# A transformer layer with a mixture of experts on one core: two weight loads placed behind a store of rows

## The chip, the cores and the metric

The kernel runs on one core of a Trainium2 chip. The time is the device time of one execution in microseconds, from runs on the chip. The core's engines are named as in the profile: PE (TensorE; PEld is its weight load), DVE (VectorE), ACT (ScalarE), POOL (GpSimd) and SP (SyncE, which here only issues DMAs). Each engine works off its own list of instructions in order; semaphores tie the lists together.

## The reference

Eight batches of 256 tokens with 256 features pass through a gated cross attention and then through a mixture of eight experts, of which each token uses two:

```python
x = x + tanh(g_xattn[0]) * xattn(layernorm(x), ctx_1024, Wq, Wk, Wv, Wo)
x = x + tanh(g_ffn[0]) * ffn(layernorm(x), gate_w, gate_up_proj, down_proj)

def ffn(x, gate_w, gate_up_proj, down_proj):       # 2048 tokens
    probs = softmax(x @ gate_w.T)
    w, idx = top_k(probs, 2)
    combine = zeros((T, 8)).at[arange(T)[:, None], idx].add(w / sum(w))
    for gup, dn, ce in zip(gate_up_proj, down_proj, combine.T):
        g, u = split(x @ gup.T, 2)                 # 1024 each
        acc = acc + ce[:, None] * (silu(g) * u @ dn.T)
    return acc
```

`xattn` has 16 query heads and 4 key heads of 16 features, 120 context tokens and rotary positions.

## The kernel before

The kernel has two stages in one program. The **first stage** goes through the eight batches, one per turn: scores, softmax, attention output, the sum with x (the semaphore `x2_ready` counts the batches), the second layer norm, and the choice of two experts per token. The batches form five sets (`SETS`: batches 0 and 1, 2 and 3, 4 and 5, 6, 7). Set by set, every token gets a place in a list that is sorted by expert (`ranks`, `slots`, `mark_places`, `invert`, `add_places`), and the finished rows of the set, with their gate weights and the two numbers of the layer norm, are stored to a scratch tensor in HBM, `rows_scratch` (`store_rows`, line 377).

The **second stage** takes the sorted list in blocks of 128 rows. For each block POOL gathers the rows from `rows_scratch` (line 509), ACT scales them (line 725), PE turns them (`transpose_x`, line 1008), multiplies them with the expert's weights (`expand`, line 1062, and `contract`, line 1084), and POOL adds the result to the output by an indirect DMA (line 567). All products are made of a high and a low part of each operand: ACT copies a piece of weights to its high part (line 671), POOL subtracts to get the low part (line 416, for expert 0 in quarters at line 422), and DVE does the same for the rows (`x_low`, line 1348).

Blocks 0 and 1 (`LEAD`) are begun early: both belong to expert 0 and take only tokens of batches 0 to 3, the sets 0 and 1. POOL gathers them in `gather_lead`, once three things are there: the list of their tokens (`lead_ready`, made by DVE in line 1457), the filler rows, and both stores of the sets 0 and 1 (`lead_rows_out`). In POOL's list this call stands between the first quarter and the other three of the last weight piece of expert 0:

```python
split_low_first(2, 0, 1)
gather_lead()
split_low_first(2, 1, 4)
```

Block 2 is gathered after the stores of all the other sets; with block 3 begins the plain course of the loop.

Weights come in pieces of 1 MB, three per expert: pieces 0 to 2 are those of expert 0, pieces 3 to 5 those of expert 1. They go through one buffer, `wraw`, with a place for each of the three. SP loads them by `load_piece(q)`, which for expert 1 and later waits until POOL has made the low part of the piece that lay there before (`w_lo`).

The order of SP's list is written by hand. Pieces 0 to 2 are loaded at the start. Then SP goes through the batches b = 0 to 7: at the turn of b it stores the rows of a set if one is due (set 1 at b = 5), waits for `x2_ready`, and stores the sum of batch b to the output (line 386). The first two pieces of expert 1 are issued in these turns by line 353 in `load_piece`. All DMAs that SP issues share one hardware queue.

On DVE the lines that matter here are 1457 (the list for blocks 0 and 1), 1305 (`mark_slots`, both operands in SBUF), 1237 to 1267 (the two best experts and the sum of a batch), 1220 (`normalise_o`, which PE's attention output of the same batch, line 928, waits for), 1250 (the start of `choose`, both operands in SBUF) and 1348 (`x_low`). On POOL line 491 (`mark_places`) makes the marks for the sorting.

Of the kernel before, what the change touches and what calls it, by code (L numbers as in the profile page):

```python
# [101 lines left out]
def build_program(nc, x_d, xT_d, ctx_d, kvw_d, wq_d, wo_d, woT_d, gu_d, dn_d, const_d, out_d):  # L102
    rows_d = nc.dram_tensor("rows_scratch", (T + P, XW), F32, kind="Internal").ap()
    ctx = ExitStack()
    with ctx:
# [225 lines left out]
        def load_xT(eng, g):  # L331
            eng.dma_start(xT_all[:, :, SPAN * g:SPAN * (g + 1)], xT_d[:, :, SPAN * g:SPAN * (g + 1)])\
               .then_inc(xT_in[g], 16)

        def load_x(eng, b):
            eng.dma_start(x[:, TB * b:TB * b + TB, :], x_v[:, TB * b:TB * b + TB, :]).then_inc(x_in[b], 16)

        @block.sync
        def _(sp):
            sp.dma_start(kvw[:, :], kvw_d).then_inc(wkv_in, 16)  # L340
            sp.dma_start(heads[:, :], wq_d).then_inc(wq_in, 16)
            load_xT(sp, 0)
            load_x(sp, 0)
            load_x(sp, 1)
            load_xT(sp, 1)

            def load_piece(q):

                e, p = divmod(q, 3)
                if e >= 1:  # L350
                    sp.wait_ge(w_lo, q - 2)
                src = gu_d[e][:, p * PIECE:(p + 1) * PIECE] if p < 2 else dn_d[e]
                sp.dma_start(wraw[:, p * PIECE:(p + 1) * PIECE], src).then_inc(w_in[p], 16)

            load_x(sp, 2)
            load_x(sp, 3)
            sp.dma_start(const[:, EARLY_CONST:NCONST], const_d[:, EARLY_CONST:NCONST]).then_inc(masks_in, 16)
            load_piece(0)
            load_xT(sp, 2)
            load_x(sp, 4)  # L360
            load_piece(1)
            load_x(sp, 5)
            load_xT(sp, 3)
            load_piece(2)
            load_x(sp, 6)
            load_x(sp, 7)
            sp.dma_start(out_d[0:P, :], x_d[T:T + P, 0:D]).then_inc(zero_out, 16)
            sp.dma_start(rows_d[0:P, :], x_d[T:T + P, :]).then_inc(rows_filler, 16)
            out_v = out_d[P:P + T, :].rearrange("(t p) d -> p t d", p=P)
            rows_v = rows_d[P:P + T, :].rearrange("(t p) d -> p t d", p=P)  # L370

            def store_rows(g):

                a, z = TB * SETS[g][0], TB * (SETS[g][-1] + 1)
                sp.wait_ge(row_ready, g + 1)
                sp.wait_ge(rstd2_ready, z if g < NS - 2 else 2 * B)
                sp.dma_start(rows_v[:, a:z, :], x[:, a:z, :]).then_inc(lead_rows_out if g <= LEAD_SET else rows_out, 16)

            for b in range(B):
                if b - 2 in ENDS:  # L380
                    store_rows(ENDS[b - 2])
                if b == B - 1:
                    store_rows(NS - 2)
                    store_rows(NS - 1)
                sp.wait_ge(x2_ready, b + 1)
                sp.dma_start(out_v[:, TB * b:TB * b + TB, :], x[:, TB * b:TB * b + TB, 0:D]).then_inc(out_init, 16)
                if 3 <= b <= 4:
                    load_piece(b)
            sp.wait_ge(x_loaded[0], 32)
            for q in range(5, 3 * E):  # L390
                load_piece(q)
            sp.wait_ge(out_init, 16 * B)
            sp.wait_ge(zero_out, 16)
            sp.wait_ge(all_landed, 1)
            sp.wait_ge(loads_ended, 1)
# [1264 lines left out]
```

## Time and profile before

| | us |
|---|---|
| median of 3 runs | 433.31 (431.94 to 433.75) |
| the profiled execution | 430.82 |
| its span | 428.8 |
| PE busy in the span | 398.6 (93%) |
| POOL, DVE, ACT busy | 251.3, 213.2, 207.0 |
| mean granted clock of TensorE | 0.981 of full speed |

The span runs from the first to the last instruction of the program that the profile shows; 2.0 us of the execution lie outside it. The profile counts an instruction as busy while it runs, waits for a port included. A row of a timeline gives the start in us from the span's start, the time from the first start to the last end of what it holds, and in brackets how long the engine stood idle before and for what. A row of stretches gives the stretch, its length, the busy time (and count) of PE, PEld, DVE, ACT and POOL in it, TensorE's granted clock, the DMA engines' busy share and GB/s. The clock is 1.00 at 2.4 GHz and 0.50 at 1.2 GHz.

### The profile page before, as it was taken

What the parts mean: (1) busy time and instruction counts of PE and PEld (TensorE: products, weight loads), DVE (VectorE), ACT (ScalarE), POOL (GpSimd) and SP (SyncE); (2) the same over time, 40 slices, a digit from 0 to 9 for tenths busy, and PEclk for the clock granted to TensorE, in tenths of its full rate; (3) what the DMA queues carried; (4) which work ended last, traced back from release to release, by engine and by line L of the source; (5) the groups of instructions that cost most, each with busy time, mean ns of one, the idle gap of its engine ahead of it and who ended that gap; (6) DMA issues with size and microseconds to landing.
All of it is one profiled execution on the core that took longest, in us unless ns stands there. A gap on an engine that the chain in (4) does not pass through costs nothing.

```text
span 428.8 us, 10531 instructions
## 1 busy us (share of the span) xinstructions
PE 398.6 (93%) x2483; PEld 335.3 (78%) x2484; DVE 213.2 (50%) x582; ACT 207.0 (48%) x452; POOL 251.3 (59%) x247
## 2 busy tenths in 40 slices
PE   6977779789899999999999999999999999999982
PEld 6644447467688888888888888888888888888872
DVE  2555898799353344444433543443344434434441
ACT  1559786546633364256327523573336435723220
POOL 3105678694596459539935963399326953992113
PEclk9998998899899999999999999999999999999998
DMA  8970016404346316414441551145411731122112
GB/s 272 401 304 25 26 53 225 152 21 128 136 134 212 50 26 203 141 25 108 155 130 25 191 152 25 25 122 166 106 25 25 221 123 26 24 33 33 14 15 32
DMA packets 19439, 46.19 MB, mean 108 GB/s; under 512 B 2304, under 2 KB 13696, under 8 KB 16320
## 3 DMA queue, kind: packets, MB, share of 16 engines
q1 hardware_dynamic: 11632, 35.18, 23.7%
q0 software_dynamic: 6528, 9.09, 12.0%
q10 hardware_dynamic: 1248, 1.57, 1.0%
q8 instruction: 12, 0.20, 0.2%
q14 instruction: 19, 0.16, 0.1%
HBM read 37.10 MB, written 9.00 MB: 108 GB/s over the span
## 4 chain that ended last, share of the span: by engine, by line
PE 72%; POOL 5%; DMA 4%; issue 2%; ACT 1%; DVE 1%; POOLq 0%; DVEq 0%
PE att L1084 21%; PE sc L1062 21%; PE qbank L1062 10%; PE misc L1062 10%; PE pT L1072 6%; DMA rows_scratch<-x 3%; POOL dn L491 2%; PE att L1008 2%; ACT gu L682 1%; DMA out<-xT_all,index_out 1%; POOL dn L422 1%; DMA xT_all<-rows_scratch,index_in 1%; POOL xT_all L509 1%; POOL route L469 0%; POOL out L567 0%
## 5 line engine op out<-in xcount | busy, mean ns | idle before, releaser
L567 POOL DMA_INDIRECT out<-xT_all,index_out x34 | 54.6, 1605 | 110.5 <-DVE xT_all L1378 101.3
L1084 PE MATMUL att<-dn,hT 128*128 x816 | 113.7, 289 | 1.5 <-DVE xT_all L1378 1.5
L1084 PEld LDWEIGHTS att<-dn,hT 128*128 128x128 f32 x816 | 101.5, 190 | 1.7 <-issue 1.7
L1062 PE MATMUL sc<-gu,xT 128*128 x408 | 102.1, 399 | 0.0
L1062 PEld LDWEIGHTS sc<-gu,xT 128*128 128x128 f32 x408 | 74.2, 188 | 14.7
L1062 PE MATMUL misc<-gu,xT 128*128 x204 | 81.2, 398 | 2.3 <-DVE xT L1348 1.1
L1062 PE MATMUL qbank<-gu,xT 128*128 x204 | 81.0, 397 | 0.0
L416 POOL TENSOR_TENSOR gu<-wraw,gu 128x2048 f32 (+1 forms) x14 | 64.5, 4623 | 1.6 <-issue 1.5
L1355 DVE TENSOR_TENSOR xT_all<-xT_all,sc 128x512 f32<-128x512 f32 x34 | 23.4, 688 | 84.1 <-ACT xT_all L766 84.1
L766 ACT ACTIVATE xT_all<-misc 128x512 f32<-128x512 f32 x34 | 20.3, 597 | 71.2 <-PE qbank L1062 71.2
L1355 DVE TENSOR_TENSOR xT_all<-xT_all,qbank 128x512 f32<-128x512 f32 x34 | 23.4, 687 | 58.8 <-ACT xT_all L766 58.8
L1062 PEld LDWEIGHTS misc<-gu,xT 128*128 128x128 f32 x204 | 39.0, 191 | 10.5 <-issue 1.9
L1359 DVE TENSOR_TENSOR hT<-pT,hT 128x512 fp32r<-128x512 f32 x68 | 46.5, 684 | 0.0
L766 ACT ACTIVATE xT_all<-sc 128x512 f32<-128x512 f32 x34 | 20.2, 595 | 52.1 <-PE sc L1062 52.1
L1062 PEld LDWEIGHTS qbank<-gu,xT 128*128 128x128 f32 x204 | 39.0, 191 | 7.2
L1072 PE MATMUL pT<-const,xT_all 128*128 128x128 f32 x272 | 40.8, 272 | 0.4 <-DVE xT_all L1355 0.3
L770 ACT ACTIVATE hT<-pT 128x512 fp32r<-128x512 f32 x68 | 40.3, 592 | 1.2 <-PE pT L1072 1.2
L1072 PEld LDWEIGHTS pT<-const,xT_all 128*128 128x128 f32 x272 | 33.5, 140 | 9.3 <-DVE xT_all L1355 0.9
L509 POOL DMA_INDIRECT xT_all<-rows_scratch,index_in x32 | 31.8, 995 | 13.5 <-issue 8.9
L671 ACT ACTIVATE gu<-wraw 128x2048 f32 (+1 forms) x16 | 30.7, 1919 | 9.9 <-PE att L1084 7.5
L416 POOL TENSOR_TENSOR dn<-wraw,dn 128x2048 f32 (+1 forms) x7 | 32.2, 4604 | 0.0
L682 ACT ACTIVATE gu<-sc,shift,rs 128x120 f32<-128x120 f32 x64 | 27.9, 459 | 5.2 <-DVE shift L1212 5.2
(202 smaller groups left out, 470.4 us busy)
## 6 DMA issues: line engine op xcount, KB each, us to landing
wraw<-in_gu SPq DMA_DIRECT2D x16, 1024.0 KB, 5.6
wraw<-in_dn SPq DMA_DIRECT2D x8, 1024.0 KB, 5.1
x<-in_x SPq DMA_DIRECT2D x8, 266.0 KB, 12.4
xT_all<-in_xT SPq DMA_DIRECT2D x4, 512.0 KB, 12.1
out<-x SPq DMA_DIRECT2D x8, 256.0 KB, 2.9
rows_scratch<-x SPq DMA_DIRECT2D x3, 532.0 KB, 3.6
out<-xT_all,index_out POOLq DMA_INDIRECT x34, 3.9
rows_scratch<-x SPq DMA_DIRECT2D x2, 266.0 KB, 4.4
```

The lines of the kernel that those rows point to most:

```text
L416: nc.gpsimd.tensor_tensor(piece_of(where, 1, p), wraw[:, p * PIECE:(p + 1) * PIECE], piece_of(where, 0, p), ALU.subtract).then_inc(w_lo, 1)
L509: nc.gpsimd.indirect_dma_start(out=xg[:, q, :], out_offset=None, in_=rows_d[0:P + ready, :], in_offset=bass.IndirectOffsetOnAxis(ap=index, ...
L567: nc.gpsimd.indirect_dma_start(out=out_d, out_offset=bass.IndirectOffsetOnAxis(ap=index, axis=0), in_=y[:, r, :], in_offset=None, compute_ ...
L671: nc.scalar.activation(piece_of(where, 0, p), wraw[:, p * PIECE:(p + 1) * PIECE], ACT.Copy).then_inc(w_hi, 1)
L682: ins = nc.scalar.activation(probs[:, b % 2, j, hh, :], score_ps(j, hh), ACT.Exp, bias=shift[:, hh // PAIR, j, hh % PAIR:hh % PAIR + 1], s ...
L766: nc.scalar.activation(silu[:, hf, :], bank[2 * hf][:, :], ACT.Silu).then_inc(silu_made, 1)
L770: nc.scalar.activation(hT[:, hf, 0, :], bank[4 + hf][:, :], ACT.Copy).then_inc(hT_hi, 1)
L1062: mm = nc.tensor.matmul(bank[2 * hf + n][:, :], xT[:, par, xp, k, :], gu_part(where, wp, k * 2 * I + col, HALF), start=(k == 0 and xp == 0 ...
L1072: mm = nc.tensor.transpose(bank[4 + hf][:, j * P:(j + 1) * P], h[:, hf, j * P:(j + 1) * P], ident)
L1084: mm = nc.tensor.matmul(bank[6][:, 0:D], hT[:, hf, hp, j * P:(j + 1) * P], dn_part(where, wp, (hf * JH + j) * D, D), start=(hf == 0 and j ...
L1355: V.tensor_tensor(h[:, hf, :], silu[:, hf, :], bank[2 * hf + 1][:, :], ALU.mult).then_inc(h_made, 1)
L1359: V.tensor_tensor(hT[:, hf, 1, :], bank[4 + hf][:, :], hT[:, hf, 0, :], ALU.subtract)\
```

## The change

Two pieces of weights, 3 and 4, are the first two of expert 1. Before, SP issued them in the turns of batches 3 and 4, right behind the output of that batch. Now it issues them in the turns of batches 5 and 6. The turn of batch 5 begins with the store of set 1, so both pieces now stand behind that store. Nothing else differs.

```diff
                 sp.wait_ge(x2_ready, b + 1)
                 sp.dma_start(out_v[:, TB * b:TB * b + TB, :], x[:, TB * b:TB * b + TB, 0:D]).then_inc(out_init, 16)
-                if 3 <= b <= 4:
-                    load_piece(b)
+                if 5 <= b <= 6:
+                    load_piece(b - 2)
             sp.wait_ge(x_loaded[0], 32)
             for q in range(5, 3 * E):
                 load_piece(q)
```

SP's list around the place, with what each row waits for; `rows_scratch<-x` is the store of a set's rows (128x4x266 for two batches), `out<-x` the output of a batch, `wraw<-in_gu` a piece of weights, and + marks what the changed kernel has, - what the one before had:

```order
 L386 DMA out<-x 128x2x256 [waits x2_ready] x3
 L377 DMA rows_scratch<-x 128x4x266 [waits rstd2_ready,row_ready]
+L386 DMA out<-x 128x2x256 [waits x2_ready] x2
+L377 DMA rows_scratch<-x 128x4x266 [waits rstd2_ready,row_ready]
 L386 DMA out<-x 128x2x256 [waits x2_ready]
 L353 DMA wraw<-in_gu 128x2048 [waits w_lo]
 L386 DMA out<-x 128x2x256 [waits x2_ready]
 L353 DMA wraw<-in_gu 128x2048 [waits w_lo]
-L377 DMA rows_scratch<-x 128x4x266 [waits rstd2_ready,row_ready]
-L386 DMA out<-x 128x2x256 [waits x2_ready] x2
 L377 DMA rows_scratch<-x 128x4x266 [waits rstd2_ready,row_ready]
```

The store of batches 2 and 3, and the outputs of batches 4 and 5 up to it, move ahead of the two pieces.

POOL's list is the same in both kernels. These rows of it wait for that store or stand behind the wait (`dn<-wraw,dn` are the quarters of the last weight piece, `xT_all<-rows_scratch,token_lead` the gathers of blocks 0 and 1):

```order
L469 TENSOR_TENSOR route<-route,odds 128x64 [waits row_ready,odds_ready,chosen_ready]
L473 TENSOR_TENSOR x<-route 128x4x8 [waits pool_step]
L491 TENSOR_SCALAR hT<-const,slot_f,value 128x128 x4
L422 TENSOR_TENSOR dn<-wraw,dn 128x512 [waits w_hi]
L509 DMA xT_all<-rows_scratch,token_lead 128x266 [waits lead_rows_out,lead_ready,rows_filler]
L509 DMA xT_all<-rows_scratch,token_lead 128x266
L422 TENSOR_TENSOR dn<-wraw,dn 128x512 [waits w_hi]
L422 TENSOR_TENSOR dn<-wraw,dn 128x512 x2
L431 TENSOR_SCALAR vareps<-mv 128x4 [waits w_lo_first,moments2]
```

Nothing moved here; the rows show what is queued behind the gather's wait on POOL.

## Rows read from the trace of the kernel before

**Rows 1.** Busy time of a stretch, from block 2 to the end.

```profile
110.11:428.80 318.69, 308.98 (x1886) 272.64 (x1886) 134.16 (x299) 138.64 (x245) 192.49 (x155) 0.99 0.34 90
```

**Rows 2.** Chain of waits, 68 to 112: start, length, what.

```profile
73.75 6.28 DMA rows_scratch<-x
...
81.04 1.25 POOL xT_all L509
82.30 0.30 issue
...
84.00 3.74 POOL dn L422 x3
```

**Rows 3.** SP in order of time, 60 to 86.

```profile
68.88 0.35 SPq L353 DMA_DIRECT2D wraw<-in_gu  x1
...
71.34 0.47 SPq L353 DMA_DIRECT2D wraw<-in_gu  x1
...
76.60 8.45 SPq L386 DMA_DIRECT2D out<-x  x2
```

**Rows 4.** DMA issues: how often, KB, median us to landing.

```profile
rows_scratch<-x SPq DMA_DIRECT2D x3, 532.0 KB, 3.6
```

**Rows 5.** Line 509, gathers: ns min/median/max; us to landing.

```profile
L509 POOL DMA_INDIRECT xT_all<-rows_scratch,index_in x32: 971/991/1119, 106.5 to 384.9; - x32
...
DMA to landing us min/median/max: 2.8/2.9/5.2
```

**Rows 6.** DVE in order of time, 77.9 to 86.

```profile
77.92 0.22 DVE L1457 SCALAR_TENSOR_TENSOR token_lead<-area,const 128x2 int32<-128x2 f32 x1
...
81.77 1.38 DVE L1305 TENSOR_TENSOR dn<-const,slot_f 128x552 fp32r<-128x552 f32 x2
83.57 0.25 DVE L1237 MAX8 top<-att 128x8 f32<-128x8 f32 x2 [0.42 <-PE att L928]
...
83.96 0.68 DVE L1267 TENSOR_TENSOR x<-att,x 128x512 f32<-128x512 f32 x1
85.30 0.42 DVE L1220 TENSOR_TENSOR oT<-misc,rdenT 128x256 f32<-128x256 f32 x1 [0.65 <-PE misc L917]
85.64 2.15 DVE L1250 TENSOR_TENSOR ties<-ties,const 128x32 f32<-128x32 f32 x1
```

**Rows 7.** PE in order of time, 81 to 112.

```profile
85.14 0.44 PE L1008 MATMUL pT<-const,xT_all 128*128 128x128 f32 x2
...
87.24 0.49 PE L1062 MATMUL misc<-gu,xT 128*128 x1 [0.30 <-issue]
...
89.50 0.50 PE L1062 MATMUL misc<-gu,xT 128*128 x1 [1.09 <-DVE xT L1348]
...
110.11 0.44 PE L1008 MATMUL att<-const,xT_all 128*128 128x128 f32 x2 [0.91 <-ACT xT_all L725]
111.49 0.50 PE L1062 MATMUL misc<-gu,xT 128*128 x1 [0.95 <-ACT xT L732]
```

**Rows 8.** POOL in order of time, three operations in 44 to 78.

```profile
44.02 1.27 POOL L422 TENSOR_TENSOR gu<-wraw,gu 128x512 fp32r<-128x512 f32 x1
...
71.66 1.48 POOL L491 TENSOR_SCALAR dn<-const,slot_f,value 128x128 fp32r<-128x128 f32 x1
...
76.79 1.27 POOL L422 TENSOR_TENSOR dn<-wraw,dn 128x512 fp32r<-128x512 f32 x1
```

**Rows 9.** DVE in order of time, two operations in 44 to 73.

```profile
44.65 0.67 DVE L1212 TENSOR_TENSOR shift<-negmax,rs 128x8 f32<-128x8 f32 x1
...
71.83 0.72 DVE L1305 TENSOR_TENSOR dn<-const,slot_f 128x552 fp32r<-128x552 f32 x1
```

**Rows 10.** ACT in order of time, 80 to 91.

```profile
84.14 0.60 ACT L725 ACTIVATE xT_all<-xT_all 128x256 f32<-128x256 f32 x1 [1.95 <-DMA xT_all<-rows_scratch,token_lead]
```

**Rows 11.** Two stretches around block 2's start, columns as in rows 1.

```profile
108.90:111.50 2.60, 0.74 (x11) 0.35 (x7) 0.89 (x3) 1.62 (x4) 0.18 (x1) 1.00 0.33 80
112.50:115.30 2.80, 2.80 (x8) 2.19 (x7) 0.70 (x2) 1.03 (x4) 1.96 (x5) 0.50 0.49 200
```

## The prediction

> **What bounds the kernel now.** I first cut the span where the loop over row blocks begins. From 110.11 us to the end PE is busy 308.98 of 318.69 us [rows 1]; every step there waits only for PE itself, and the list of PE's waits between 112 and 417 us is empty. So no transfer in the loop matters, and this change touches none there. What it can do is to let the loop begin earlier: a microsecond won before the first matmul of block 2 (111.49 us, [rows 7]) is a microsecond of the whole, and nothing later gives it back.
>
> Then I read the chain of waits in the stretch that the moved loads fall into [rows 2]. The store of the rows of batches 2 and 3 is issued at 73.75 and takes 6.28 us, to 80.03. POOL stands at its gather of the first 128 rows (line 509) for it, starts at 81.04, gathers a second time, and from 84.00 to 87.74 splits the last three quarters of a weight piece (line 422). From there POOL's work runs without a gap of note into the last rows' store and the gather of block 2, whose landing ends PE's wait before 110.11 [rows 7]. The reader is to see that the slow store lies at the head of this chain.
>
> Why it is slow stands in SP's queue [rows 3]: a 1 MB piece issued at 68.88, another at 71.34, then the store on the same queue. Of the three stores of this size the median is 3.6 us [rows 4]; this one takes 6.28.
>
> **What the change removes.** The two pieces go behind the outputs of batches 5 and 6. The store itself is issued at the same time, since it waits for POOL's share-out of batches 2 and 3. Alone it lands at 73.75 + 3.6 = 77.35, so 2.7 us earlier. That is not what POOL gains, because the gather has two more conditions. POOL is busy with the first quarter of line 422 until 76.79 + 1.27 = 78.06 [rows 8], and DVE ends the list of row numbers (line 1457) at 77.92 + 0.22 = 78.14 [rows 6]. The list is what comes last now. Before, POOL needed 81.04 - 80.03 = 1.01 us from the landing to the gather; I take the same after the list, 79.15. The gathers thus begin 1.9 us earlier.
>
> **Where a part of it is lost.** The two gathers took 2.96 us (81.04 to 84.00), with 0.30 between them [rows 2]; the 32 later ones take 0.99 each, at most 1.12 [rows 5], so two of these would be 2.3. So POOL comes to line 422 between 79.15 + 2.3 = 81.45 and 79.15 + 2.96 = 82.1, where it was 84.00. Exactly there DVE has two operations of line 1305, from 81.77 to 83.15 [rows 6], both of whose operands lie in SBUF, as do those of line 422. Such pairs hinder one another in this trace, in both directions:
> - POOL behind DVE: the operation of line 491 that began at 71.66 took 1.48 us and ended 0.59 us after the second line 1305 [rows 8 and 9]; it did not get in between the two.
> - DVE behind POOL: the tiny line 1212 took 0.67 us, to 45.32, beside a quarter of line 422 that ended at 45.29 [rows 8 and 9]; line 1250 took 2.15 us, from 85.64 to 87.79, that is to the end of POOL's three quarters (87.74), past a border between two of them at about 86.5.
>
> I take it that DVE comes first with both its operations, because the later end of 81.45 to 82.1 is nearer to what the two lead gathers really took, and that POOL follows as at 71.66. Then POOL begins at about 83.0 and ends its 3.74 us at 86.75 instead of 87.74: **1.0 us earlier**. The bounds of this term: POOL unhindered from 81.45 would end 2.6 us earlier; with DVE shut out meanwhile, see the second rival.
>
> **What follows from 1.0 us.** Line 1250 starts at 85.64 as before and is let in at 86.75, so it ends 1.0 us earlier too, and with it the low halves of the first rows, for which PE waits 1.09 us (before 89.50, [rows 7]). PE's first four matmuls (from 87.24) don't move; the rest moves by 1.0, which still lies inside the 1.09. So POOL, DVE and, through them, ACT and PE all move by the same 1.0 us from 89.5 on; what joins later (ranks, share-outs, the last store, the gather of block 2, the tables) moves as a whole. The waits at its end, 0.91 and 0.95 us before 110.11 and 111.49 [rows 7], stay. Next late is again the last store with the gather of block 2.
>
> **What the change adds.** Piece 3 is now issued right behind the output of batch 5, at 76.60 + 0.4 = 77.0, and runs beside the two gathers. Gathers land after 2.8 to 5.2 us, 2.9 in the median [rows 5]. At 79.15 the first lands between 82.0 and 84.35. ACT took these rows at 84.14, as soon as they had landed [rows 10], and PE turned them at 85.14 [rows 7], right behind its matmuls for batch 7, which don't move; a landing at 84.35 costs 0.2 us at most, one at 82.0 nothing. I take 0. Piece 4 goes out at about 85.1; both pieces land before 93, and ACT turns to them only once PE is at work on block 1, so their delay is free; SP's next load waits for a gather in any case. SP's waits for the piece buffers were met by 68.88 and 71.34 [rows 3], long before the new places. The outputs of batches 4 and 5 that move ahead are waited for only by the first scatter, in the loop. Instructions are neither added nor removed.
>
> **Sum.** The profiled execution takes 430.82 us, of which 428.8 is span. 1.0 less is 429.8 for an execution like it. The median of the three runs is 433.31, 2.5 above the profiled one; I set the same 1.0 against it: **432.3**.
>
> **A rule against the trace.** Line 1250 shows DVE shut out over a border between two POOL instructions. The Trainium skill (SBUF — State Buffer, section "Who interferes with whom") has it that a DVE instruction with two SBUF inputs and a GpSimd instruction that reads SBUF exclude each other, and that the first to issue holds the port for one whole instruction, the other until that is finished. By that rule line 1250 would have run at 86.5; the trace does not agree by 1.2 us there, while it agrees at 45.29. By that rule, were POOL first at 81.5, the two engines would take turns, and three quarters and two of line 1305 would end at 81.5 + 3.74 + 1.38 = 86.6: the sum stays within 0.1 us, and only the second rival falls away.
>
> **The rivals.**
> - *More than 1.0, and the clock with it.* If POOL begins its quarters unhindered (82.0 to 85.7, or between DVE's two operations), it gains 1.2 to 2.0 us, and line 1250 finds no POOL at 85.64. Then PE has less to wait before 111.49. After 108.90 to 111.50, in which PE was busy 0.74 of 2.60 us, its clock was 0.50, so 1.2 GHz, all through 112.50 to 115.30 [rows 11]; of these 2.80 us half, 1.4, are lost. If the waits shrink, the clock may stay at 2.4 GHz. For: the gathers may be as short as all the others. Against: line 1305 stands in the way in most alignments. Time: 433.31 less 1.2 to 3.4 = 429.9 to 432.1.
> - *Slower: DVE shut out.* If POOL's second quarter begins before about 81.7 and DVE is then shut out to the end, as line 1250 was, line 1305 runs from 85.2 to 86.6 instead of 81.77 to 83.15. Lines 1237 to 1267 take 1.07 us (83.57 to 84.64), so line 1220 comes at 87.7 instead of 85.30, and PE's attention output and its first matmuls 2.4 us later, at 89.6. The rest follows 1.17 us behind, at 90.8 instead of 89.50: 1.3 us late. Of these the wait of 0.91 before 110.11 covers most, and 0.4 remains. PE stands idle for over 2 us more at 85 to 88 as well; a second stretch at 1.2 GHz there costs another 1.4. Time: 433.7 to 435.1. It decides at 81.7, within my bounds for POOL's arrival, but at their early end.
> - *No change.* The store lands sooner, but the list, the gathers beside piece 3 and line 1305 use it all up. POOL would have to reach line 422's second quarter behind both line 1305 and a slow gather, at 83.5 or later. Or the store stays slow, when the output of batch 4 ahead of it is the cause. Time: 432.9 to 433.5.
>
> **How the numbers follow.** Forecast 0.42, more than 1.0 0.30, shut out 0.12, no change 0.16. A measurement of this kernel can hardly tell less than 0.5%, 2.2 us, from no change, so the border is at 431.1. Below lie most of the second case and those of the forecast in which the clock falls in with it: 0.30. Above 435.5 lies the worst of the shut-out case with the scatter of the runs (431.94 to 433.75): 0.07. Within: 0.63. The range goes from 429.9, the best end of the second case, to 434.3, into the shut-out case.
>
> **What would show it.** The store issued at about 73.75 should land after 3.4 to 3.9 us; the first gather should begin at 78.9 to 79.3; line 1305 should still take 0.73 each and POOL's next quarter begin or be drawn out behind it, ending three quarters at about 86.75; line 1250 should end with it; PE's wait before its fifth expert matmul should be near 0.1; the loop's first matmul at 110.5. I am wrong if the gather's first rows land behind 84.5, if line 1305 is the one drawn out, or if the clock's stretches differ between the two traces: each such stretch is worth more than the change itself.

## The result, and the profile after

The changed kernel took **434.02 us** (median of 20 runs, 430.68 to 437.1) where the kernel before took 432.12 beside it (20 runs): a ratio of **1.0044, interval [1.0023, 1.0066]**. It is slower by some 1.9 us; the forecast had been 1.0 faster. The time lies inside the range, and in the span of the second rival, "Slower: DVE shut out" (433.7 to 435.1). In a later comparison the same kernel came to 1.0024 [0.9998, 1.0049], an interval that just takes in 1. So the loss is some 1 to 2 us.

The profiled execution took 434.79, of which 432.7 is span (430.82 and 428.8 before). The engines' busy time on the page, where PE had 398.6 before:

```profile
PE 404.8 (94%) x2483; PEld 340.8 (79%) x2484; DVE 215.4 (50%) x582; ACT 206.8 (48%) x452; POOL 251.6 (58%) x247
```

PE does the same matmuls in 6.2 us more, since its clock was lower in this execution (0.958 of full speed in the mean, 0.981 before). That sum is no measure of the loss: in the second profile of the same kernel, below, it was 398.0. The loop over row blocks, from block 2's first matmul on, answers to [rows 1]:

```profile
115.71:432.70 316.99, 307.43 (x1884) 271.39 (x1884) 133.03 (x297) 137.04 (x243) 192.32 (x154) 0.99 0.34 88
```

Before, the same stretch was 428.8 - 111.49 = 317.31 long. The loop is as it was; it begins 4.22 us later. So the loss lies ahead of it. Not all of the 4.22 belongs to the change: DVE's line 1457, the list that ends ahead of the lead gathers, already comes 1.74 us later, at 79.66 for 77.92 [rows 6]. I take this as chance, as the start of the list differs by 1.3 to 2.8 us between two profiles of one kernel (table below). The first stage of this execution ran at a clock of 0.72 in 60 to 72 us (0.86 before), while in the second profile of the same kernel it was 1.00 there and the list came at 78.28. I therefore count from the list on: before, block 2's first matmul came 111.49 - 77.92 = 33.57 us behind it; now it comes 115.71 - 79.66 = 36.05 behind it. In this pair of profiles **2.5 us were lost between the two.**

The store first. DMA issues of the stretch 70 to 95 us (answers to [rows 4]), and POOL in order of time (answers to [rows 2]):

```profile
rows_scratch<-x SPq DMA_DIRECT2D x1, 532.0 KB, 3.7
```

```profile
77.75 1.28 POOL L422 TENSOR_TENSOR dn<-wraw,dn 128x512 fp32r<-128x512 f32 x1
80.85 1.25 POOL L509 DMA_INDIRECT xT_all<-rows_scratch,token_lead  x1 [1.82 <-DVE token_lead L1457]
82.40 0.97 POOL L509 DMA_INDIRECT xT_all<-rows_scratch,token_lead  x1 [0.30 <-issue]
83.38 3.74 POOL L422 TENSOR_TENSOR dn<-wraw,dn 128x512 fp32r<-128x512 f32 x3
```

The store takes 3.7 us in place of 6.28, and POOL's releaser is now the list, as forecast. The two gathers take 83.38 - 80.85 = 2.53 us, where they took 2.96. Less the 1.74, POOL comes to its three quarters at 81.64 on the time scale of before: inside the forecast's bounds of 81.45 to 82.1, and just under the 81.7 at which the second rival decides. Now DVE at that moment (answers to [rows 6]):

```profile
82.84 0.22 DVE L1296 TENSOR_REDUCE slot_i<-route 128x8 int32<-128x64 f32 x1
83.09 4.06 DVE L1298 TENSOR_SCALAR slot_i<-slot_i 128x8 int32<-128x8 int32 x1
87.19 0.17 DVE L1299 CAST slot_f<-slot_i 128x16 f32<-128x16 int32 x1
87.40 1.38 DVE L1305 TENSOR_TENSOR dn<-const,slot_f 128x552 fp32r<-128x552 f32 x2
88.69 0.24 DVE L1237 MAX8 top<-att 128x8 f32<-128x8 f32 x2
...
89.07 0.68 DVE L1267 TENSOR_TENSOR x<-att,x 128x512 f32<-128x512 f32 x1
89.67 0.41 DVE L1220 TENSOR_TENSOR oT<-misc,rdenT 128x256 f32<-128x256 f32 x1
90.00 0.18 DVE L1250 TENSOR_TENSOR ties<-ties,const 128x32 f32<-128x32 f32 x1
```

This is the row to read. Line 1298, an operation on 8 numbers per partition, takes 4.06 us, from 83.09 to 87.15. POOL's three quarters run from 83.38 to 87.12. Before, the same line took 0.17:

```profile
81.35 0.17 DVE L1298 TENSOR_SCALAR slot_i<-slot_i 128x8 int32<-128x8 int32 x1
```

DVE began it beside POOL's second gather and did not finish before all three quarters were done. Alone it would have ended at 83.26, 0.12 us ahead of the quarters. But the gather, which ran to 83.37, held it (experiment 4 shows the gather's part by itself), and the first quarter began 0.01 us behind the gather. Everything behind it on DVE is late, down to line 1220, which PE's attention output of the last batch waits for. Line 1250, which had taken 2.15, is free (0.18). PE in order of time (answers to [rows 7]):

```profile
86.71 0.44 PE L1008 MATMUL pT<-const,xT_all 128*128 128x128 f32 x2
90.14 2.13 PE L928 MATMUL att<-wo,oT 128*128 128x264 f32 x4 [3.00 <-DVE oT L1220]
...
91.69 1.00 PE L1062 MATMUL misc<-gu,xT 128*128 x1
92.49 0.63 PE L1062 MATMUL qbank<-gu,xT 128*128 x1
...
113.79 0.43 PE L1008 MATMUL att<-const,xT_all 128*128 128x128 f32 x2
115.71 0.50 PE L1062 MATMUL misc<-gu,xT 128*128 x1 [1.48 <-issue]
```

PE waits 3.00 us for line 1220, and its first expert matmuls then take 0.63 each; at full clock such a matmul takes 0.39 (below). The clock of 82 to 98, ahead in the changed kernel and behind it in the kernel before:

```profile
82.00:98.00 16.00, 12.46 (x62) 8.77 (x61) 14.60 (x50) 5.65 (x15) 14.29 (x20) 0.68 0.42 144
```

```profile
82.00:98.00 16.00, 14.16 (x94) 9.34 (x93) 14.11 (x53) 7.02 (x17) 14.75 (x20) 0.91 0.12 34
```

PE is busy 1.7 us less, and the clock falls from 0.91 to 0.68 of full speed. The wait of 0.91 ahead of line 1008 [rows 7] is gone, since PE is now later than the transfers. The chain of waits says the same:

```profile
83.09 4.07 DVE slot_i L1298
...
87.43 0.62 issue
88.05 0.73 DVE dn L1305
89.07 0.68 DVE x L1267
89.75 0.34 DVE oT L1220
90.14 2.13 PE att L928 x4
```

At the head of the late part there is no longer a store, but one small DVE operation.

### The profile page after: what moved, and what is told of

Same layout as the page of the kernel before. It is cut to its first block, busy times and chain, and to the rows that moved or that the text cites. A ratio compares the mean times of both kernels' runs of the same rounds, so it can differ in the third digit from the quotient of the medians.

```text
span 432.7 us, 10531 instructions
## 1 busy us (share of the span) xinstructions
PE 404.8 (94%) x2483; PEld 340.8 (79%) x2484; DVE 215.4 (50%) x582; ACT 206.8 (48%) x452; POOL 251.6 (58%) x247
## 3 DMA queue, kind: packets, MB, share of 16 engines
q10 hardware_dynamic: 1248, 1.57, 1.0%
## 4 chain that ended last, share of the span: by engine, by line
PE 77%; DVE 5%; issue 1%; DMA 1%; ACT 1%; POOL 0%; DVEq 0%; POOLq 0%
PE sc L1062 22%; PE att L1084 22%; PE misc L1062 11%; PE qbank L1062 11%; PE pT L1072 6%; PE att L1008 2%; DMA out<-xT_all,index_out 1%; PE att L928 1%; DVE slot_i L1298 1%; DVE dn L1305 1%; ACT gu L682 1%; PE att L974 1%; POOL out L567 0%; PE misc L904 0%; PE misc L913 0%
```

## The experiments

The theory: POOL's quarters, run one behind the other, keep DVE's line 1298 out until the last has ended; PE's wait for line 1220, and the low clock behind it, turn that into time. The rivals: piece 3, now beside the gathers, costs the time; or the earlier store costs nothing and gains nothing, and the loss is chance.

As the first stage differs by chance from profile to profile, I give for each kernel the distance from the start of line 1457 to block 2's first matmul, beside the measured ratio to the kernel before. Two profiles of one kernel differ in this distance by 0.3 to 2.0 us, and the kernel before has one profile only, so a single row ranks nothing.

| kernel | line 1457 | block 2 | distance, us | ratio | interval |
|---|---|---|---|---|---|
| before | 77.92 | 111.49 | 33.57 | 1 | |
| changed | 79.66 | 115.71 | 36.05 | 1.0044 | 1.0023 to 1.0066 |
| changed, again | 78.28 | 113.84 | 35.56 | 1.0024 | 0.9998 to 1.0049 |
| both pieces at batch 6 | 78.22 | 114.93 | 36.71 | 1.0014 | 0.9988 to 1.004 |
| the same, again | 81.05 | 115.80 | 34.75 | 1.0048 | 1.0023 to 1.0073 |
| POOL pauses between quarters | 79.23 | 114.06 | 34.83 | 1.000 | 0.998 to 1.002 |
| PE kept busy | 78.30 | 112.31 | 34.01 | 1.0003 | 0.9981 to 1.0026 |
| last quarter later | 79.30 | 113.34 | 34.04 | 0.9988 | 0.9961 to 1.0015 |
| line 1305 first | 77.43 | 110.37 | 32.94 | 0.9978 | 0.9958 to 0.9997 |
| the same, again | 79.36 | 112.61 | 33.25 | 0.9984 | 0.996 to 1.0008 |
| slots first | 79.29 | 112.48 | 33.19 | 0.9955 | 0.9929 to 0.9982 |
| the same, again | 80.56 | 112.83 | 32.27 | 0.9998 | 0.9969 to 1.0026 |
| before, no quarters | 78.54 | 109.98 | 31.44 | 0.995 | 0.9929 to 0.997 |
| changed, no quarters | 78.19 | 109.75 | 31.56 | 0.994 | 0.992 to 0.996 |

**1. The order that the prediction had assumed.** POOL waits for both operations of line 1305 before it begins the quarters.

```diff
-                    split_low_first(2, 1, 4)
+                    pool.wait_ge(upto_ready, 6); split_low_first(2, 1, 4)
```

> The changed kernel, in which POOL also waits, ahead of the last three quarters of line 422, until DVE has done line 1305 for batch 5. The theory (POOL's quarters shut DVE out at lines 1298 and 1305, and that delays the attention output of batch 7 by about 2.5 us): line 1298 takes 0.17 to 0.3 us instead of 4.06, line 1220 of batch 7 comes about 2 us earlier than in the changed kernel, POOL's quarters end near 87 us, line 1250 is held up to their end as in the kernel before, and the time is 0.5 to 1.5 us below the kernel before, a ratio of 0.997 to 0.999. The rival (pieces 3 and 4 in their new place disturb the gathers): no gain over the changed kernel, a ratio near 1.004.

Measured: 0.9978 [0.9958, 0.9997]. DVE in order of time, and POOL and PE:

```profile
80.87 0.28 DVE L1298 TENSOR_SCALAR slot_i<-slot_i 128x8 int32<-128x8 int32 x1
81.40 1.38 DVE L1305 TENSOR_TENSOR dn<-const,slot_f 128x552 fp32r<-128x552 f32 x2
85.76 0.87 DVE L1250 TENSOR_TENSOR ties<-ties,const 128x32 f32<-128x32 f32 x1
```

```profile
80.18 0.97 POOL L509 DMA_INDIRECT xT_all<-rows_scratch,token_lead  x1 [0.30 <-issue]
82.86 3.72 POOL L422 TENSOR_TENSOR dn<-wraw,dn 128x512 fp32r<-128x512 f32 x3 [1.71 <-DVE dn L1305]
```

```profile
108.99 0.44 PE L1008 MATMUL att<-const,xT_all 128*128 128x128 f32 x2 [0.93 <-ACT xT_all L725]
110.37 0.71 PE L1062 MATMUL misc<-gu,xT 128*128 x1 [0.95 <-ACT xT L732]
```

POOL gives up 1.71 us and the whole gains: with this one wait the change is worth 0.22%, 0.95 us. The interval goes from 0.1 to 1.8 us, so that it meets the forecast's 1.0 this closely is in part luck; run again (under number 7) it came to 0.16%, 0.7 us, with 1 inside the interval. In both traces POOL's quarters end at 87.07 on the time scale of before, 0.67 us earlier than the 87.74 there, where the forecast had 86.75; it begins them 0.3 later than forecast. The two waits at the end are 0.93 and 0.95, as they were [rows 7]. So under its own assumption the forecast's sum has the right sign and about the right size, and the assumption is what fell. Both pieces stand in their new place here too, and nothing is lost.

**2. A pause behind each quarter.** POOL waits for the end of every quarter before it issues the next, so the quarters no longer follow without a gap.

```diff
-                    split_low_first(2, 1, 4)
+                    [(split_low_first(2, n, n + 1), pool.wait_ge(w_lo_first, 9 + n)) for n in (1, 2, 3)]
```

> The changed kernel, in which POOL waits for the end of each of the three quarters before it begins the next. The theory with exclusion per instruction: DVE is let in at the first pause, so line 1298 ends at the end of the first of the three quarters, about 1.3 us after its start instead of 4.06, lines 1305 and the remaining quarters take turns, and the ratio is 0.998 to 1.001. If DVE needs POOL to be idle for longer than such a pause, line 1298 still takes about 4 us and the ratio stays near 1.004. The rival of the disturbed gathers expects 1.004 as well.

Measured: 1.000 [0.998, 1.002].

```profile
82.67 1.62 DVE L1298 TENSOR_SCALAR slot_i<-slot_i 128x8 int32<-128x8 int32 x1
84.54 3.40 DVE L1305 TENSOR_TENSOR dn<-const,slot_f 128x552 fp32r<-128x552 f32 x2
```

```profile
82.97 4.38 POOL L422 TENSOR_TENSOR dn<-wraw,dn 128x512 fp32r<-128x512 f32 x3
```

Line 1298 ends at 84.29, with the first quarter (84.26), not with the third: 1.62 us in place of 4.06. The second quarter begins 0.07 us behind the end of the first. Then the engines take turns, and line 1305 takes 3.40 in place of 1.38. That the quarters came one right behind the other is what had kept DVE out past the first. PE still waited 2.45 us for line 1220, so only a part came back.

**3 and 4. Without the three quarters, in the order of before and of after.**

```diff
-                    split_low_first(2, 1, 4)
+                    pool.sem_inc(w_lo_first, 3)
```

The kernels leave out the low part of three quarters of that weight piece; a line not shown here sets it to zero at the start.

> The kernel before without the last three quarters of line 422: the low part of that part of one weight piece is left out and stays zero. The theory: line 1250 takes 0.2 to 0.3 us instead of 2.15, POOL is 3.7 us earlier after the gathers, and the time falls by 1.0 to 2.0 us, a ratio of 0.995 to 0.998. The rival of the disturbed gathers says nothing of this kernel beyond a small gain.

> The changed kernel without the last three quarters of line 422: the low part of that part of one weight piece is left out and stays zero. The theory: without the quarters the earlier gather does no harm, so the changed order is as fast as the order of before without quarters or faster by up to 1 us; a ratio of 0.993 to 0.998. The rival of the disturbed gathers: the changed order loses its 1.9 us here too, against the order of before without quarters.

Measured: 0.995 [0.9929, 0.997] and 0.994 [0.992, 0.996]. In the first the store still took 6.9 us, in the second 4.1, and the distances are the same within 0.1 us. Without the quarters the earlier store is worth nothing that these runs can tell: ahead of block 2 PE then waits 1.48 and 1.57 us for something that the trace does not name, and not for a gather. And the quarters cost 0.5% in the order of before but 1.0% in the changed one (0.8% by the second comparison). The loss of the change is what the same three quarters cost more in their new place.

Experiment 4 also shows line 1298 beside the gather alone: it begins at 81.62 and takes 0.28 us, to 81.90, where the second gather ends too.

**5. Both pieces in the turn of batch 6**, so that no piece runs beside the first gather.

```diff
-                if 5 <= b <= 6:
-                    load_piece(b - 2)
+                if b == 6:
+                    load_piece(3); load_piece(4)
```

> The changed kernel with both pieces issued in the turn of batch 6, so that no load runs beside the first gather. The theory (POOL's quarters shut DVE out): as the changed kernel, a ratio of 1.003 to 1.006, with line 1298 again over 3.5 us. The rival (piece 3 beside the gather is the cause): the loss is gone, a ratio of 0.997 to 1.000, with the first gather landing after 2.9 to 3.1 us instead of 4.14.

Measured: 1.0014 [0.9988, 1.004], which alone decides nothing. But in its trace the lead gathers land after 2.8 and 3.1 us (2.9 and 4.1 in the changed kernel), and line 1298 still reads

```profile
81.66 4.04 DVE L1298 TENSOR_SCALAR slot_i<-slot_i 128x8 int32<-128x8 int32 x1
```

I ran it again beside the changed kernel:

> The changed kernel as it stands, timed beside the other three. Theory (DVE's line 1298 is shut out by the three quarters of line 422, and PE's wait for oT costs it the clock): 1.004 of the kernel before again, between 1.002 and 1.007, line 1298 about 4 us, PE's wait for oT about 3 us. Rival (the loss of the first comparison was chance): 1.000 or below with the same trace.

> Both pieces issued in the turn of batch 6, so that the first gather has no piece beside it. Theory: the same time as the changed kernel in this comparison, within 0.2 per cent, since line 1298 is shut out alike. Rival (piece 3 beside the first gather costs the time): at least 0.3 per cent below the changed kernel, at the time of the kernel before or under it.

Measured: 1.0024 for the changed kernel, and 1.0048 [1.0023, 1.0073] for this one. It is no faster, and in experiments 1 and 4, where both pieces stand as in the changed kernel, the loss is gone. So piece 3 beside the gather is not the cause. The second profile of the changed kernel shows the same collision at another time of the first stage:

```profile
81.71 4.05 DVE L1298 TENSOR_SCALAR slot_i<-slot_i 128x8 int32<-128x8 int32 x1
```

```profile
84.44 0.41 PE L1008 MATMUL pT<-const,xT_all 128*128 128x128 f32 x2 [0.50 <-ACT xT_all L725]
88.74 2.13 PE L928 MATMUL att<-wo,oT 128*128 128x264 f32 x4 [3.89 <-DVE oT L1220]
90.33 0.96 PE L1062 MATMUL misc<-gu,xT 128*128 x1
```

Here PE did wait 0.50 us for the gathered rows, but behind that it stood another 3.89 us for line 1220, so the gathered rows did not set the time.

**6. The last quarter behind the share-outs.** Two quarters behind line 1305, the third where POOL is done with the last set.

```diff
-                    split_low_first(2, 1, 4)
-                    pool.wait_ge(w_lo_first, 3 * (PIECE // CHUNK))
-                    pool.sem_inc(w_lo, 1)
+                    pool.wait_ge(upto_ready, 6); split_low_first(2, 1, 3)
...
-            share_out(NS - 1)
+            share_out(NS - 1); split_low_first(2, 3, 4); pool.wait_ge(w_lo_first, 12); pool.sem_inc(w_lo, 1)
```

> The changed kernel, in which POOL waits for line 1305 of batch 5, then makes two quarters, and the last quarter only behind the last share-out. The theory: line 1298 and 1305 undisturbed, line 1250 takes 0.2 to 0.4 us, POOL is 1.3 us earlier than with all three quarters in place, and the ratio lies between that kernel's 0.998 and the 0.994 of the one without quarters: 0.994 to 0.997. If the last quarter then shuts DVE out in the sorting of the last sets, or PE waits for it in the contraction of block 0, the ratio is 0.998 or more.

Measured: 0.9988 [0.9961, 1.0015], no better than number 1.

```profile
100.11 1.35 POOL L422 TENSOR_TENSOR dn<-wraw,dn 128x512 fp32r<-128x512 f32 x1
```

```profile
99.73 2.06 DVE L1321 TENSOR_SCALAR hT<-const,slot_f,value 128x128 fp32r<-128x128 f32 x4
```

```profile
102.59 0.64 PE L974 MATMUL att<-dn,hT 128*128 128x138 f32 x4 [1.37 <-DVE dn L1305]
```

Line 1250 is down to 0.25 us, but the quarter now meets line 1321, the marks of the last batch on DVE: its four operations take 2.06 us in place of 1.11, since the third is held until the quarter ends at 101.46. Line 1305, right behind, takes its usual 0.72 but starts late, and PE waits 1.37 us for it (0.40 in the changed kernel). The collision moved; it did not go.

**7. Only line 1298 first.** POOL waits for the slots, and then races line 1305.

```diff
-                    split_low_first(2, 1, 4)
+                    pool.wait_ge(slot_ready, 3); split_low_first(2, 1, 4)
```

> The changed kernel, in which POOL waits ahead of the three quarters only until DVE has ended line 1299, so that line 1305 and the next quarter are ready at about the same time. What the prediction took for granted is put to the test: DVE comes first with both lines 1305 (0.73 us each) and POOL's quarter is drawn out to 2.7 us, the ratio 0.998 to 1.000. If instead POOL gets in behind the first line 1305 and keeps the port, the second one takes 3 to 4.5 us and the ratio is 1.001 to 1.004.

> POOL waits for line 1298's third slots before the three quarters. Theory: line 1298 under 0.3 us, and some 0.8 per cent below the changed kernel, 0.993 to 0.998 of the kernel before. Rival (the first gain was chance, and the quarters' collision with line 1305 gives it back): within 0.2 per cent of the kernel before.

> POOL waits for both operations of line 1305 before the three quarters. Theory: 0.996 to 0.9995 of the kernel before, as the order that the prediction had assumed gives, near to the kernel in which POOL waits for the slots alone. Rival: as long as the kernel before, within 0.1 per cent, or longer.

Measured: 0.9955 [0.9929, 0.9982], and again 0.9998 [0.9969, 1.0026]; number 1 beside the latter 0.9984 [0.996, 1.0008]. Both versions end below the changed kernel of the same comparison (431.07 and 430.67 for 433.0). Against the kernel before the gain is 0 to 0.5%, and of four intervals two leave out 1. The two can't be told apart. The first time of this kernel lies below both cases that had been expected for it, and the second one where the rival had it, so its gain over the kernel before is not shown. What the trace of this one shows:

```profile
82.72 0.29 DVE L1298 TENSOR_SCALAR slot_i<-slot_i 128x8 int32<-128x8 int32 x1
83.26 2.45 DVE L1305 TENSOR_TENSOR dn<-const,slot_f 128x552 fp32r<-128x552 f32 x2
```

```profile
83.31 4.76 POOL L422 TENSOR_TENSOR dn<-wraw,dn 128x512 fp32r<-128x512 f32 x3 [0.29 <-DVE slot_f L1299]
```

With line 1305 just ahead of POOL, the engines took turns: line 1305 took 0.73 and 1.80, the quarters 1.81, 1.77 and 1.27; in the second profile they take 2.45 and 4.75 together. Neither did DVE run both operations first, as the forecast had it, nor was it shut out to the end.

**8. PE kept busy while it waits.** Twenty matmuls on ones, whose result nobody reads, behind the turning of block 0 (the profile lists them as 40).

```diff
-                    transpose_x(0)
+                    transpose_x(0); pe.wait_ge(lead_ready, 1); warm_up(20)
```

> The changed kernel with 20 matmuls of 128x128 ones (the result is overwritten) in PE's list between the turning of block 0's rows and the attention output of batch 7, where PE stood idle for 3.0 us. What it tells is how much of the loss is the clock: DVE is shut out as before (line 1298 about 4 us). If the 1.2 GHz stretch that followed the idle time makes up most of the loss, the ratio falls from 1.004 to between 0.999 and 1.002; if the wait itself is the loss, it stays at 1.003 to 1.006.

Measured: 1.0003 [0.9981, 1.0026].

```profile
82.00:98.00 16.00, 15.72 (x131) 12.67 (x131) 14.59 (x49) 6.56 (x16) 14.09 (x21) 1.00 0.30 98
```

```profile
84.18 4.63 PE L867 MATMUL qbank<-ones 128*128 128x128 f32 x40
88.79 1.16 PE L928 MATMUL att<-wo,oT 128*128 128x264 f32 x4
...
90.56 0.40 PE L1062 MATMUL qbank<-gu,xT 128*128 x1
90.79 0.39 PE L1062 MATMUL misc<-gu,xT 128*128 x1
```

Line 1298 takes 4.07 us here too, and PE's attention output begins at 88.79, as in the second profile of the changed kernel (88.74), with the list at the same time (78.30 and 78.28). But the clock is 1.00 in place of 0.79, line 928 takes 1.16 for 2.13, the expert matmuls 0.39 for 0.63, and block 2 begins 1.5 us earlier (112.31 for 113.84). So in these two traces 1.5 us hang on the clock behind PE's wait. In times, 1.0003 lies clear of neither result of the changed kernel (the intervals overlap), so that size rests on the traces.

## Why the prediction was right and wrong

- **The time lies inside the range, but not for the forecast's reason.** The forecast of 432.3 had the wrong sign; the range reached up to 434.3 to take in a part of the second rival.
- **The store: right.** Forecast 3.4 to 3.9 us, measured 3.7. Of the 2.6 us that it lands sooner hardly anything reaches the end, even without the quarters (experiments 3 and 4).
- **The list binds next, and the gathers begin at 79.15: right.** On the time scale of before it is 80.85 - 1.74 = 79.11.
- **POOL reaches the quarters between 81.45 and 82.1: right**, at 81.64. The end I leaned to was wrong. I took "what the two lead gathers really took", 2.96, over the 2.3 of the later ones; 2.53 it was. In every other trace the second gather takes 0.97 us; before, where it began beside line 1305, it took 1.40. I had taken a duration that may have held the very collision that the move takes away. That line 1305 made it longer is not shown: in experiment 3 the first gather ran beside both operations of line 1305 and took 1.25 us, as everywhere.
- **"I take it that DVE comes first with both its operations": this is the step that failed.** I had looked at line 1305 alone, since both its operands lie in SBUF, and not at the operation ahead of it. Line 1298 reads one operand only, but was hindered all the same, and it was the one that POOL met: on the time scale of before it starts at 81.35, is held by the gather, and the quarters follow at 81.64. It cost DVE 4.06 - 0.17 = 3.9 us, and PE 3.00 us of waiting. Where line 1305 is made to come first, 0.95 and 0.7 us are won in two comparisons (the interval of the second takes in 1), near to the 1.0 of the rest of the sum.
- **"Slower: DVE shut out" came true**, with another line in the place of 1305. It had line 1220 at 87.7; on that scale it comes at 89.67 - 1.74 = 87.93. It had PE idle over 2 us (3.00) and a second stretch at 1.2 GHz (the matmuls of 0.63). Its price, 0.4 to 1.8 above 433.31, fits the measured 1 to 2 us. What was off was its chance, 0.12. Its condition, a start before 81.7, lay well inside my bounds (81.45 to 82.1), and the trace of before held the pattern: line 1250 shut out past a border [rows 6].
- **Piece 3 beside the gathers at no cost: right** (experiment 5).
- **The rule weighed ahead of it.** I took from the Trainium skill (SBUF — State Buffer, section "Who interferes with whom") only the clause on two SBUF inputs. The same section names tensor_scalar among the operations that can use both of DVE's ports, if their operands meet some conditions, and so can meet GpSimd. Line 1298 is a tensor_scalar, and the trace agrees that it is held: 4.06 us for 0.17. By the same section the engine that comes second waits for one whole instruction. That fits the turns of experiment 7, 0.73 and 1.80 us, but not line 1298 in the changed kernel, which waited for the end of a gather and for three quarters, 4.06 us; there the measurement decides.

What stays open: why DVE gets in between two quarters in experiment 7, and in the changed kernel doesn't. That an operation queued right behind a running one gets in more easily would fit; it wasn't tried.

## What to carry to other kernels

A release that comes earlier moves everything behind it on its engine. Before counting the gain, lay the moved instructions over the other engine's list at the new time and look at every operation there, the tiny ones with one operand too; and don't take over a duration that may hold the collision one is about to move. Where a run of POOL operations meets DVE operations that the critical engine waits for, one wait that lets DVE go first can be worth more than the early start: here POOL gave up 1.7 us, and the kernel gained over the changed one. And a wait of the engine that sets the end is paid twice if its clock falls behind it.

## What the runs showed that I had not expected

- An operation with a single SBUF operand (line 1298) was held by POOL for 4.04 to 4.07 us in five profiles, across the border from the gather to the first quarter and two borders between quarters. With a pause of 0.07 us between the quarters it got in behind the first of them, after 1.62 us.
- Beside the later part of the second gather it is held too, to the gather's end: 0.28 us at 80.87, when the gather ended at 81.15 (experiment 1). So it was in all six profiles in which it meets the end of the gather and no quarter follows at once: 0.28 or 0.29 us. In the kernel before it ran beside the first part of the first gather, at 81.35, and took its 0.17. And the reduction ahead of it in the changed kernel (line 1296, 0.22) went through beside the gather untouched.
- Matmuls that compute nothing of use kept TensorE at full clock across a wait of 4 us: 1.00 in 82 to 98 where it was 0.79.
